# Earlier norm and expert choice for the first half of the images, and first products run three pairs ahead, in a fused transformer kernel

**Profile.** How to read it: one execution, slowest core, us unless ns; L and a number is a source line. 1 busy time by engine, 2 the same in 40 slices (tenths; PEclk the granted TensorE clock), 3 DMA queues, 4 the chain that set the end, 5 groups by cost and what they waited for, 6 DMA issues and landing times.

```text
span 313.3 us, 6605 instructions
## 1 busy us (share of the span) xinstructions
PE 285.1 (91%) x2341; PEld 229.6 (73%) x2341; DVE 201.2 (64%) x464; ACT 160.4 (51%) x314; POOL 123.2 (39%) x125
## 2 busy tenths in 40 slices
PE   8989999999998999979897999899987999999990
PEld 5968876773434455756566988899986999999890
DVE  0656776464587323989985797669485877644336
ACT  2646757565553453344515584656754675444400
POOL 7096575322892002000000069966796053223220
PEclk9999999999999999999999999999999999999997
DMA  7999300009999972800003000084228622211144
GB/s 234 411 439 429 144 3 3 2 8 325 291 159 180 178 108 71 355 6 0 0 3 142 2 0 2 0 319 168 81 66 284 230 67 85 88 50 37 41 141 130
DMA packets 24031, 41.39 MB, mean 132 GB/s; under 512 B 8032, under 2 KB 17864, under 8 KB 23488
## 3 DMA queue, kind: packets, MB, share of 16 engines
q1 hardware_dynamic: 15328, 34.11, 35.3%
q10 hardware_dynamic: 7024, 3.37, 5.7%
q0 software_dynamic: 1648, 3.50, 3.4%
HBM read 30.78 MB, written 10.19 MB: 131 GB/s over the span
## 4 chain that ended last, share of the span: by engine, by line
PE 68%; DVE 16%; ACT 8%; issue 5%; DMA 1%; DVEq 1%; ACTq 1%; SPq 0%
PE ps L1681 11%; PE ps L1683 10%; PE ps L1682 10%; PE ps L1661 4%; PE ps L1667 3%; PE ps L1883 3%; PE ps L1914 3%; PE ps L1756 3%; PE ps L1675 3%; PE ps L1770 3%; PE ps L1734 2%; PE ps L2280 2%; DVE acc L1646 2%; DMA X<-patches 1%; PE ps L1657 1%
## 5 line engine op out<-in xcount | busy, mean ns | idle before, releaser
L651 POOL TENSOR_TENSOR wslot<-wraw,wslot 128x352 fp32r<-128x352 f32 (+1 forms) x34 | 34.2, 1007 | 2.5
L693 POOL DMA_INDIRECT yd<-yrow,xrow x16 | 17.8, 1111 | 42.0 <-ACT yrow L1039 42.0
L667 POOL CAST rows<-cst 96x6 uint32<-96x6 f32 x2 | 0.3, 190 | 58.3 <-DVE xlo L1092 58.3
L898 ACT ACTIVATE wslot<-wraw 128x1408 fp32r<-128x1408 f32 (+1 forms) x19 | 21.2, 1121 | 1.9 <-issue 1.9
L1681 PE MATMUL ps<-wslot,xT_hi 128*128 x64 | 21.9, 343 | 0.0
L1683 PE MATMUL ps<-wslot,xT_hi 128*128 x64 | 20.6, 323 | 0.0
L1682 PE MATMUL ps<-wslot,xT_lo 128*128 x64 | 20.6, 323 | 0.0
L1883 PE MATMUL ps<-w1a,xn 128*64 x32 | 16.0, 607 | 0.5 <-issue 0.4
L1613 DVE TENSOR_TENSOR hp<-sil_t,ps 128x352 f32<-128x352 f32 x16 | 8.3, 520 | 12.4 <-PE ps L1683 8.6
L1883 PE MATMUL ps<-w1s,xn 128*64 128x512 f32 x32 | 15.6, 605 | 0.6 <-DVE w1s L1233 0.6
L707 ACT ACTIVATE sq<-xc 128x576 f32<-128x576 f32 x10 | 6.8, 682 | 17.7 <-DVE xc L1070 17.7
(11 more groups left out here) (295 smaller groups left out, 941.4 us busy)
## 6 DMA issues: line engine op xcount, KB each, us to landing
xd<-pad SPq DMA_DIRECT2D x1, 6144.0 KB, 43.7
wraw<-moe_gu SPq DMA_DIRECT2D x7, 704.0 KB, 6.0
w1a<-w1x SPq DMA_DIRECT2D x1, 4096.0 KB, 17.6
w2a<-w2x SPq DMA_DIRECT2D x1, 4096.0 KB, 25.4
wraw<-moe_down SPq DMA_DIRECT2D x6, 384.0 KB, 6.4
wraw<-moe_gu ACTq DMA_DIRECT2D x3, 704.0 KB, 4.5
xrow<-xd SPq DMA_DIRECT2D x16, 128.5 KB, 2.1
fw<-ffn_w SPq DMA_DIRECT2D x2, 1024.0 KB, 9.0
```

The source lines that it names most:

```text
L651: pool.tensor_tensor(lo[:, piece], raw[:, piece], hi[:, piece].bitcast(F32), ALU.subtract)\
L693: pool.indirect_dma_start(yd, bass.IndirectOffsetOnAxis(xrow[t % ROW_SLOTS][:, EMB:EMB + 1].bitcast(U32), 0), yrow[:, t % 2, :], None).the ...
L898: act.activation(hi, raw, ACT.Copy).then_inc(S["w_hi"], 1)
```

**Timings so far.**

| what | before |
|---|---|
| median of 3 runs | 315.45 us |
| profiled execution: its time, its span | 315.15 us, 313.3 us |
| TensorE busy | 285.1 us (91%) |
| VectorE, ScalarE, GpSimd busy | 201.2, 160.4, 123.2 us |
| granted TensorE clock, mean | 0.995 |
| second half's choice ready (VectorE, in the trace) | 88.73 us |
| first product of pair 0 begins, of pair 4 ends | 71.30 us, 94.53 us |
| end of the first feed-forward's last product with Wo, and the queries behind it | 128.67 us |

**Reference program.**

```python
h = patchify(images) @ W_proj.T + b + pos            # 16 images x 36 tokens, 256 features
h = h + attention(layernorm(h))                      # 16 heads of 16, causal, ALiBi bias
x = layernorm(h)                                     # the stage that the change acts on:
last = x[:, -1, :]                                   # last token of each image
logits = gelu(last @ Wp1 + bp1) @ Wp2 + bp2          # 8 experts
sel = argmax(softmax(logits))                        # one expert for each image
r = gelu(x @ W1[sel] + b1[sel]) @ W2[sel] + b2[sel]  # 256 -> 512 -> 256
h = h + x + 0.3 * (r @ Wo + bo)
h = h + linear_attention_block(layernorm(h))         # with a feed-forward of 1024
h = h + mixture_of_experts(layernorm(h))             # top 2 of 8 experts, and a shared one
```

**Patch.** Half 0: its mean and variance come before the values of pairs 4 and 5 in TensorE's order, VectorE makes the square that ScalarE made, the scaled tokens and the predictor come ahead of the last pairs' scaling, and the value product of pair 7 and its scaling come behind half 0's predictor. Five and eight filler matmuls stand where twelve did. The feed-forward: products of a pair go to one of three PSUM banks instead of two, and the transposes, second product and last transposes of a pair come one pair later than before behind the first products; the transposes have one bank instead of two. Half 1's mean comes behind pair 0's first product, its choice is taken ahead of the first product of pair 4. For half 1, exp(d) is made as (1 + tanh(d/2)) / (1 - tanh(d/2)), so ScalarE keeps its GELU table there, and VectorE has five more small operations.

```diff
...
+UP_BANK = (0, 1, 4)
+TURN_BANK = 2
+ROWS_BANK = 5
+RESULT_BANK = 3
...
             for p in range(PAIRS + 2):
+                if p == PAIRS + 1:
+                    act.preload_act_table_set("gelu_and_others")
+                    predictor_gelu(0)
+                    act.preload_act_table_set("natural_log_exp_and_others")
                 if p >= 2:
                     turned_probs(p - 2)
                 if p == 1:
                     value_blocks(1)
                 if p == PAIRS:
-                    square(1, 0)
-                if p == PAIRS + 1:
                     inverse_root(1, 0)
...
+            def predictor_tanh(t):
+                act.wait_ge(S["p2_logit"], t + 1)
+                act.activation(ex8[:, t, :], lg[:, t, :], ACT.Tanh, bias=nmx[:, t:t + 1], scale=0.5)\
+                   .then_inc(S["p2_exp"], 1)
...
-            act.preload_act_table_set("gelu_and_others")
-            predictor_gelu(0)
-            act.preload_act_table_set("natural_log_exp_and_others")
             predictor_exp(0)
...
             act.activation(w1s[:, 0, 1, :], w1a[:, bass.ds(e, 1), 1, :], ACT.Copy).then_inc(S["w1_second"], 1)
+            one_hot_columns(0)
             square(1, 1)
-            one_hot_columns(0)
             inverse_root(1, 1)
             act.preload_act_table_set("gelu_and_others")
...
+            def hidden_gelu(p):
+
+                act.wait_ge(S["f1_mm"], p + 1)
+                if p >= 2:
+
+                    act.wait_ge(S["f1_t"], p - 1)
+                act.activation(hg[:, p % 2, :], ps[:, UP_BANK[p % 3], :], ACT.Gelu).then_inc(S["f1_gelu"], 1)
...
+                    hidden_gelu(p)
+                if p == 0:
                     predictor_gelu(1)
                 if 1 <= p <= PAIRS:
                     second_matrix(p - 1)
-
                 if p == 2:
-                    act.preload_act_table_set("natural_log_exp_and_others")
-                    predictor_exp(1)
-                    act.preload_act_table_set("gelu_and_others")
+                    predictor_tanh(1)
...
                     one_hot_columns(1)
-
+                    act.wait_ge(S["pad_ready"], 1)
+                    with nc.allow_non_contiguous_dma(reason="one number a row"):
+                        act.dma_start(xd.rearrange("(b p) f -> p b f", p=TILE)[:, :, EMB], pad_id[:, :].bitcast(F32))\
+                           .then_inc(S["prefilled"], 16)
...
+            def predictor_logits(t):
+                dve.wait_ge(S["p2_mm"], t + 1)
+                link(dve.tensor_tensor(lg[:, t, :], ps[0:8, NORM_BANK[1][t], 32:40], col("bp2", 0, EXP)[0:8], ALU.add))
+                link(dve.max(mx8[:, t, :], lg[:, t, :]))
+                dve.tensor_scalar(nmx[:, t:t + 1], mx8[:, t, 0:1], -0.5 if t else -1.0, None, ALU.mult)\
+                   .then_inc(S["p2_logit"], 1)
+
+            def predictor_pick(t):
+                dve.wait_ge(S["p2_exp"], t + 1)
+                if t == 1:
+                    dve.tensor_scalar(lg[:, t, :], ex8[:, t, :], -1.0, 1.0, ALU.mult, ALU.add)
+                    link(dve.tensor_scalar(pr8[:, t, :], ex8[:, t, :], 1.0, None, ALU.add))
+                    link(dve.reciprocal(lg[:, t, :], lg[:, t, :]))
+                    link(dve.tensor_tensor(ex8[:, t, :], pr8[:, t, :], lg[:, t, :], ALU.mult))
+                    link(dve.tensor_reduce(sm8[:, t:t + 1], ex8[:, t, :], AX.X, ALU.add))
+                link(dve.reciprocal(rs8[:, t:t + 1], sm8[:, t:t + 1]))
+                link(dve.tensor_scalar(pr8[:, t, :], ex8[:, t, :], rs8[:, t:t + 1], None, ALU.mult))
+                link(dve.max(mx8[:, t, :], pr8[:, t, :]))
+                dve.max_index(pick[:, t, :], mx8[:, t, :], pr8[:, t, :]).then_inc(S["pick_ready"], 1)
...
                 if p == PAIRS - 1:
                     centre(1, 0, h)
-
...
+                    dve.wait_ge(norm_dve[0], NORM_DVE["centre", 1])
+                    dve.tensor_tensor(sq[:, :, half(0)], xc[:, :, half(0)], xc[:, :, half(0)], ALU.mult)\
+                       .then_inc(norm_act[0], 1)
+                if p == PAIRS:
+                    scale(1, 0, xn)
+                if p == PAIRS + 1:
+                    predictor_logits(0)
+                if 3 <= p < PAIRS + 2:
+                    scale_values(p - 3)
...
-            predictor_logits(0)
             predictor_pick(0)
...
             first_matrix(0)
             one_hot(0)
+            scale_values(PAIRS - 1)
+            first_matrix(1)
             centre(1, 1, h)
-
-            for p in range(PAIRS + 4):
+            first_matrix(2)
+            scale(1, 1, xn)
+
+            def turned_rows(p):
+
+                dve.wait_ge(S["f1_t"], p + 1)
+                if p >= 2:
+
+                    dve.wait_ge(S["f2_mm"], p - 1)
+                dve.tensor_copy(hgT[:, p % 2, :, :], ps[:, TURN_BANK, :].rearrange("p (k n) -> p k n", k=FC))\
+                   .then_inc(S["f1_T_ready"], 1)
...
+            for p in range(2, PAIRS + 4):
+                if p == 3:
+                    predictor_logits(1)
+                if 3 < p < PAIRS - 1:
+                    first_matrix(p + 1)
+                if p <= PAIRS + 1:
+                    turned_rows(p - 2)
+                if p == 2:
+                    first_matrix(p + 1)
                 if p == 3:
                     predictor_pick(1)
                     one_hot(1)
-                if p + 1 < PAIRS:
                     first_matrix(p + 1)
-                if p == 0:
-                    scale(1, 1, xn)
+                if 4 <= p < 4 + HALVES:
+                    residual(p - 4)
+                if p == PAIRS:
+                    add_ffn(0)
+                if p == PAIRS + 1:
+                    centre(2, 0, h)
                 if p >= 4:
...
+                    turned_result(p - 4)
...
-            for p in range(2, PAIRS + 3):
+            for p in range(2, PAIRS + 2):
                 if p < PAIRS:
                     scores(p)
-                if p <= PAIRS + 1:
-                    turn_probs(p - 2)
-                if p >= 3:
-                    values(p - 3)
-                if p == PAIRS + 2:
-                    predictor_up(0)
+                turn_probs(p - 2)
 
                 if p == PAIRS - 1:
                     pe.wait_ge(S["attn_added"], HPAIRS)
@@ -1839,14 +1867,14 @@
                 if p == PAIRS:
                     variance(1, 0)
                 if p == PAIRS + 1:
-                    keep_busy(0, 3)
-
-            keep_busy(5, 2)
+                    predictor_up(0)
+                if p >= 3:
+                    values(p - 3)
+
             predictor_down(0)
-            keep_busy(5, 3)
-            pe.wait_ge(S["attn_added"], PAIRS)
-            mean(1, 1, h)
-            keep_busy(5, 4)
+            keep_busy(0, 5)
+            values(PAIRS - 1)
+            keep_busy(0, 8)
...
-                if p >= 2:
-
-                    pe.wait_ge(S["f1_gelu"], p - 1)
+                if p >= 3:
+
+                    pe.wait_ge(S["f1_gelu"], p - 2)
                 if p == HPAIRS - 1:
 
                     pe.wait_ge(norm_dve[1], 4)
                 for k in range(CH):
+                    if p % HPAIRS == 0 and k == 1:
+                        turn_hot(p // HPAIRS)
                     if p == 0 and k == 1:
-                        turn_hot(0)
                         pe.wait_ge(S["w1_second"], 1)
                     for i in range(2):
                         if k == 0 and i == 1:
                             pe.wait_ge(S["w1_copied"], p + 1)
-                        pe.matmul(ps[64 * i:64 * i + 64, p % 2, :], xn[:, k, slot(2 * p + i)],
+                        pe.matmul(ps[64 * i:64 * i + 64, UP_BANK[p % 3], :], xn[:, k, slot(2 * p + i)],
                                   up_weights(p, i, k), start=(k == 0), stop=False)
...
             def turn_rows(p):
                 pe.wait_ge(S["f1_gelu"], p + 1)
-                if p >= 2:
-
-                    pe.wait_ge(S["f1_T_ready"], p - 1)
+                if p >= 1:
+
+                    pe.wait_ge(S["f1_T_ready"], p)
...
-            for p in range(PAIRS + 3):
+            for p in range(PAIRS + 4):
                 if p < PAIRS:
                     load_expert(p)
                     rows_up(p)
-                if 1 <= p <= PAIRS:
-                    turn_rows(p - 1)
+                if p == 0:
+                    pe.wait_ge(S["attn_added"], PAIRS)
+                    mean(1, 1, h)
+                if p == 1:
+                    variance(1, 1)
                 if p == 2:
+                    predictor_up(1)
+                if p == 3:
                     predictor_down(1)
                 if 2 <= p <= PAIRS + 1:
-                    rows_down(p - 2)
-                if p >= 3:
-                    turn_out(p - 3)
-
-                if p == 0:
-                    variance(1, 1)
-                if p == 1:
-                    predictor_up(1)
-                if p == 3:
-                    turn_hot(1)
-
-                if p == PAIRS - 1:
```

(108 more changed lines are left out.)

**Outcome.** The kernel now needs 2.8% more time.

The changed kernel took 324.68 us (median; 323.8 to 327.35) against 316.28 us for the kernel before, run beside it (315.43 to 317.68): a ratio of 1.0275, with a 95% interval from 1.0197 to 1.0353. The profiled execution is the longest of the changed kernel's: 327.35 us, span 325.5 us, against 315.15 us and 313.3 us before. Ratios leave out two runs in a slower state, one of the kernel before (698.92 us) and one with the choice ahead of pair 3 (326.7 us).

A forecast was written before the change was run, and what follows sets the result against it. The stage was taken as bound by TensorE, nearly full from pair 5 on. Pair 4's first product, due by 92.4 us to break even, was expected at about 94 us, losing 1.5 us: 316.8 us, range 312.3 to 320.3 us.

The forecast's parts named there:

- the side, and why the new order is tighter: Whole kernel: slower by 0.5%, as pair 4's first product has 3.07 us less behind it and must end by 92.4 us.
- half 0's choice some 2 us earlier: Before pair 0's first product: half 0's choice comes some 2 us earlier, its norm no longer queuing behind pairs 5 and 6.
- half 1's norm does not start earlier: Half 1's norm: pair 7's scaling now comes behind half 0's choice, so no earlier start; no size given.
- the tanh form gives back what the table load saved: Half 1's softmax: 1.28 us saved, given back in five small VectorE operations; choice at about 88 to 90 us.
- pair 4's first product at about 94 us: Feed-forward: choice at about 89 us and a 2.47 us copy put this product's end at about 94 us, losing 1.5 us.
- from pair 5 on nothing is won: Feed-forward's later pairs: TensorE is nearly full and the chain of waits runs through its matmuls alone, so no gain.

**Why the prediction was wrong.**

**The main cause.** Half 1's choice of experts came 3.9 us later than before (92.64 us for 88.73), in an order that has one pair's second product less to do meanwhile. TensorE idled for 3.88 us, and its clock then stood at 1.2 GHz for some 10 us. The choice was late because its logits began 3.1 us later (86.95 us for 83.87) and because the small VectorE operations of the tanh form then waited for GpSimd's passes. The second decides: with exp put back in the new order the choice came at 88.53 us although the logits began at 86.24 us, and with six zero matmuls taken out the logits began at 84.11 us and the choice still came at 91.13 us. With GpSimd's splitting held back until the choice, and no other edit, the step from tanh to choice took 1.7 us instead of 4.5, the stretch from pair 7's scores to the next norm 76.7 us instead of 85.7, and the kernel 1.0122 times the one before instead of 1.0275; its logits, too, came 1.2 us earlier, as a copy of weights no longer waited. The tanh form and the new order were both needed for the whole loss: with exp in place of tanh in the new order the ratio was 1.016, and with tanh alone in the old order 1.0076.

What remains with an early choice, 1.2% and 1.6% in these two kernels of the new order, has other causes, of which the last pairs are one. And an early choice did not show in the time each time: with the choice taken ahead of pair 3's first product it came at 88.65 us and the stretch fell to 78.0 us, but the ratio stayed at 1.0256, with a later fall of the clock in the profile.

**Right: the side, and why the new order is tighter.** The forecast said slower, since pair 4's first product has the steps of one pair less (3.07 us) ahead of it; it gave 0.31 to a loss of over 1%. The trace shows the tighter order: before, TensorE had work until 90.8 us and met a choice at 88.7; after, it ran dry at 89.6 us.

```profile
90.36 0.44 PE L1924 MATMUL ps<-cst,rr 128*128 128x128 f32 x2
```

That is the row of before at which TensorE's work ahead of pair 4 ends.

**Right, and without effect: half 0's choice some 2 us earlier.** Counted from pair 7's scores it came 2.5 us earlier (67.05 - 54.58 = 12.47 us for 69.05 - 54.03 = 15.02). The zeros behind pair 7's values, 3.72 us of them, held pair 0's first product to 70.74 us, against 71.30 before. With six zero matmuls taken out pair 0 began at 67.81 us, and the time still did not fall, as the choice of half 1 followed GpSimd's passes.

**Too mild: half 1's norm does not start earlier.** It started later: its mean came behind pair 0's first product, at 73.19 us for 68.51, and the logits 3.1 us later than before. The forecast put nothing for this.

**Wrong: the tanh form gives back what the table load saved.** This is the step that failed. The forecast set five small operations against one load of 1.28 us and so put the choice at 88 to 90 us. It had the row that told otherwise: one 8x8 operation of 1.64 us before. The tanh form has more such operations, each of which can meet another pass of up to 2.35 us: two of its own took 0.64 and 2.09 us, and a third, which both forms have, 0.58 us. From the start of the logits to the choice it was 5.7 us, with exp 2.3 us in the same order. Nor would the load have cost time there: with exp put back, it ended at 85.02 us, before the logits came. The Trainium skill, SBUF — State Buffer, section "Who interferes with whom", has this as a rule: a VectorE operation in a two-port mode, or with two inputs in SBUF against a GpSimd operation that reads SBUF, contends for a shared pair of ports, and the loser "fully blocks" for the whole instruction. The trace agrees: the 8x8 product ends within 0.02 us of GpSimd's pass. The same section of the Trainium skill says that a reduction never contends on this chip, and here the one behind the product takes 0.15 us in the middle of a pass.

**Wrong: pair 4's first product at about 94 us.** It ended at 99.8 us. About 4 us are the later choice, and the rest is the clock: its matmuls took 1.06 us where 0.59 is usual. The forecast had priced a wait as its own length. With nine zero matmuls in the wait the clock stayed at 2.4 GHz there and pair 4's product ended at 97.1 us, with the choice as late as 91.97 us.

**Incomplete: from pair 5 on nothing is won.** Nothing was won, but the forecast put no loss there, and the last pairs lost about 2.3 us. TensorE's idle time behind pair 7's first product grew from 0.46 to 2.27 us, of which 1.1 us ended with ScalarE's evictions, one of them behind a weight copy and a table load, and 0.55 us with a copy of VectorE's. This was read from the trace and not tried by itself. It fits that with the choice early again, by an earlier place, by exp or by GpSimd held back, the stretch was still 2.2 to 3.7 us longer than before.

**What to carry to other kernels.**

Price a small VectorE operation that runs beside GpSimd's long passes by up to the length of a pass and not by its own: here an 8x8 product took 0.15 us alone and 2.09 us beside a pass, so a form with more operations lost against a table load of 1.28 us, which would have fitted into idle time. Not every small operation waits: a reduction to 8x1 took 0.15 us beside a pass. When products are moved ahead, count what is left for TensorE to do while it waits for the next decision, and put that against the time of the decision; a wait of 3.88 us cost another 4.3 us of the stretch, as the clock fell behind it. Look for fillers that end after the wait they were meant for: here half 0's earlier choice gave nothing for that reason.

**What the runs showed of the hardware beyond that.**

The clock stayed at half while TensorE was almost fully busy: in the stretch from 95 to 100 us it was busy for 4.73 of 5 us at a granted clock of 0.50. Falls also came at short waits far behind the change. In the kernel with the choice ahead of pair 3 TensorE's waits in the 15 us before such a fall, in the next layer's attention, were of at most 1.08 us, and yet:

```profile
150.00:155.00 5.00, 3.42 (x30) 2.28 (x27) 4.71 (x16) 3.12 (x6) 0.00 (x0) 1.00 0.00 0
155.00:160.00 5.00, 5.00 (x28) 3.57 (x30) 3.92 (x15) 1.84 (x5) 0.00 (x0) 0.63 0.00 0
160.00:165.00 5.00, 5.00 (x32) 3.58 (x31) 3.03 (x12) 0.76 (x3) 0.00 (x0) 0.69 0.02 5
```

In the kernel before, the same stretches had a clock of 1.00 in the profile. What follows the feed-forward took 187.9 us with that fall (319.9 - 131.97), and 185.1 us in the kernel with GpSimd held back (316.6 - 131.46), whose clock stood at 1.00 there. So two kernels that differ by 1.3 us in the stretch that was changed differ by 3.3 us in the spans of their profiles, and a gain in one stage has to be read from that stage as well as from the ratio. What decides whether such a fall comes was not tried.
